# The expert stage's first two samples taken together, behind the tail of the first attention

## The diff under test

Between A and B:

- Steps 1 and 2 of stage B treat samples 0 and 1 together (step 1 their attention, step 2 their gates); each further sample comes one step earlier than before, and the chunks begin in step 3 instead of 4. Sample 1 gets buffers and PSUM banks of its own. B has one step fewer.
- The norms of samples 0 and 1 run behind steps 16 to 18 of stage A. `before_b` is no longer called by the four computing engines; waits on single signals of A take its place.
- ScalarE's 16 blocks of the weight split move into steps 7 to 14 of A; VectorE's blocks move behind A's steps 18 to 20 (first half) and into steps 1 and 2 of B (second half).
- In each of steps 1 and 2 of B, 13 matmuls of the identity with itself write 128 columns of bank 7, which nobody reads.

Between C and D:

- D's steps -4 to 1 run one for one behind C's steps 33 to 38, on each engine, in place of after C; `before_d` goes. D's own loop starts at step 2.

The core of the diff (ScalarE, VectorE and GpSimd are changed in the same way as TensorE where not shown):

```diff
-def pipeline(eng, lag, step, lead=0):
+def pipeline(eng, lag, step, lead=0, behind=None):
 
     for i in range(-lead, B + lag):
         step(Step(i))
-
-
-def pipeline_of_two_layers(eng, lag, step, lead):
+        if behind is not None:
+            behind(i)
+
+
+def pipeline_of_two_layers(lag, step, lead, next_from, next_step):
 
     for i in range(-lead, 2 * B + lag):
         step(Step(i, layers=2))
+        if i >= next_from[0]:
+            next_step(i - next_from[0] + next_from[1])
...
-        rrw = w_b[:, 512:1024]
+        rrw = w_b[:, 1024:1536]
         score_banks = [banks[k] for k in (1, 2, 4, 5)]
         LAG_A = 6
 
-        def pe_a(pe):
+        SPLIT_STEPS = range(7, 15)
...
+                if s.i in SPLIT_STEPS:
+                    act.wait_ge(in_b, 32)
+                    for j in (s.i - SPLIT_STEPS[0]) * 2, (s.i - SPLIT_STEPS[0]) * 2 + 1:
+                        half_, hi = (0, w1_hi) if j < SPLIT_BLOCKS else (NW, w2_hi)
+                        k = j % SPLIT_BLOCKS * DF0
+                        nc.scalar.activation(hi[:, k:k + DF0], pw[:, half_ + k:half_ + k + DF0], ACT.Copy)\
+                            .then_inc(split_hi, 1)
...
-        LAG_B = 5
+        LAG_B = 4
         W2_BEHIND, GATED_BEHIND = 3, 4
-        h_banks = [banks[k] for k in (1, 4, 5)]
+        h_banks = [banks[k] for k in (3, 4, 5)]
+        s_bank = [banks[4] if a == 1 else banks[1] for a in range(B)]
+        v_bank = [banks[5] if a == 1 else banks[2] for a in range(B)]
+        P_of = [w_b[:, 768:1280].rearrange("p (t n) -> p t n", t=NT) if a == 1 else P_b for a in range(B)]
+        PT_of = [w_b[:, 1280:1792].rearrange("p (c n) -> p c n", c=NT) if a == 1 else PT_b for a in range(B)]
+        at_of = [summed_flat[:, 3 * T:4 * T] if a == 1 else at_b for a in range(B)]
+        sums_of = [tiny_b[:, 7, :] if a == 1 else tiny_b[:, 2, :] for a in range(B)]
+        rc_of = [tiny_b[:, 4, :] if a == 1 else tiny_b[:, 3, :] for a in range(B)]
+        hT_of = [(hT if a % 4 < 2 else h2T)[:, a % 2, :] for a in range(B)]
+        own = [1 if a == 1 else 0 for a in range(B)]
...
+        def samples(i, lag):
+
+
+            first = [a for a in (0, 1) if i == lag]
+            return first or [a for a in (i - lag + 1,) if lag < i and a < B]
 
         def chunk_at(i, k, behind):
 
 
-            g = (i - 4) * SLOTS_S + k - behind
+            g = (i - 3) * SLOTS_S + k - behind
             return divmod(g, CHUNKS) if 0 <= g < PAIRS * CHUNKS else (None, None)
 
         def pair_done(i):
 
-            return (i - 6) // 2 if i % 2 == 0 and 0 <= i - 6 < B else None
+            return (i - 5) // 2 if i % 2 == 1 and 0 <= i - 5 < B else None
+
+        UNREAD = {4: 3, 10: 8, 13: 2}
...
-                n, a, o, r = sample(i), sample(i - 1), sample(i - 2), sample(i - 3)
+                norms, atts, outs, turned = (samples(i, lag) for lag in range(4))
+                if i == 1:
+                    pe.wait_ge(SA["og"], SA.n("og", B))
                 for k in range(SLOTS_S):
-                    if k == 1 and r is not None:
-                        pe.wait_ge(LB["h"], LB.n("h", i))
+                    for _ in range(UNREAD[k] if i < 3 and k in UNREAD else 0):
+                        nc.tensor.matmul(banks[7][:, 0:128], ident, ident, start=True, stop=True)
+                    for r in turned if k == 1 else ():
+                        pe.wait_ge(LB["h"], LB.n("h", i + 1))
                         pe.wait_ge(SB["gt"], SB.n("gt", r * 3 + 3))
-                        nc.tensor.transpose(banks[0][0:NT * E0, 0:128], gates_b[:, r % 2, :], ident)\
+                        nc.tensor.transpose(banks[0][0:NT * E0, own[r] * 128:own[r] * 128 + 128],
+                                            gates_b[:, r % 2, :], ident)\
...
+            def early(i):
+                if i == B + 2:
+                    pe.wait_ge(SA["sg"], SA.n("sg", B))
+                    for n in (0, 1):
+                        norm_transpose(pe, LB, 0, n, n, banks[0][:, n * T:(n + 1) * T])
+
+            def rest():
+                for i in range(1, B + LAG_B):
+                    step(i)
+            return early, rest
...
+        W1_BEHIND = (range(0, 2), range(2, 5), range(5, 8), ())
+        W2_ORDER = (0, 1, 3, 4, 5, 6, 7, 2)
+
+        def w1_rest(dve, blocks):
+
+            for j in blocks:
+                c = slice(j * DF0, (j + 1) * DF0)
+                dve.wait_ge(split_hi, j + 1)
+                nc.vector.tensor_tensor(out=w1_lo[:, c], in0=pw[:, c], in1=w1_hi[:, c].bitcast(fp32), op=ALU.subtract)\
+                    .then_inc(split_done, 1)
+
+        def w2_rest(dve, first):
+
+            for j in W2_ORDER[first:first + 2]:
+                dve.wait_ge(SA["wo"], SA.n("wo", B))
+                dve.wait_ge(split_hi, 2 * SPLIT_BLOCKS)
+                nc.vector.tensor_tensor(out=w2_lo[:, j * DF0:(j + 1) * DF0],
+                                        in0=pw[:, NW + j * DF0:NW + (j + 1) * DF0],
+                                        in1=w2_hi[:, j * DF0:(j + 1) * DF0].bitcast(fp32), op=ALU.subtract)\
+                    .then_inc(split_done, 1)
...
+                    if i < 3 and k in (5, 12):
+                        w2_rest(dve, 4 * (i - 1) + (0 if k == 5 else 2))
...
+            def early(i):
+                if i == B:
+                    dve.wait_ge(in_b, 32)
+                    nc.vector.tensor_scalar(bq_scaled, col(PACK_B, pb, "bq"), SCALE_B, None, ALU.mult)\
+                        .then_inc(prep_b, 1)
+                    dve.wait_ge(SA["x"], SA.n("x", 2))
+                    for n in (0, 1):
+                        norm_stats(dve, LB, 0, n, n, X)
+                if i == B + 1:
+                    for n in (0, 1):
+                        norm_apply(dve, LB, 0, n, n, X)
+                if i >= B + 2:
+                    w1_rest(dve, W1_BEHIND[i - B - 2])
...
-                    if k == 0 and i == 4:
+                    if k == 0 and i == 3:
...
+        D_FROM = (2 * B + 1, -4)
...
+            for b in range(2):
+                mod_rows_d(sp, b)
...
+        D_FIRST = 2 * B + LAG_C - D_FROM[0] + D_FROM[1]
...
+            def rest():
+                for i in range(D_FIRST, B + LAG_D):
+                    step(i)
+                    for g in slots_of(i):
+                        slot(g)
+                for g in range(6, SLOTS_D + 2):
                     slot(g)
-            for g in range(6, SLOTS_D + 2):
-                slot(g)
+            return step, rest
 
         def act_d(act):
             def exps(b, h):
...
-        def before_d(eng):
-            eng.wait_ge(SCX["x"], SCX.n("x", B))
-            eng.wait_ge(in_d, 32)
-            eng.wait_ge(prep_d, 2)
...
-            pe_a(pe)
-            before_b(pe)
-            pe_b(pe)
+            b_early, b_rest = pe_b(pe)
+            pe_a(pe, b_early)
+            b_rest()
             before_c(pe)
-            pe_c(pe)
-            before_d(pe)
-            pe_d(pe)
+            pe.wait_ge(in_d, 32)
+            pe.wait_ge(prep_d, 2)
+            d_step, d_rest = pe_d(pe)
+            pe_c(pe, d_step)
+            d_rest()
 
```

More of the change, by code:

```diff
@@ L460, in step, with act_a @@
                     ins.then_inc(SA["wo"], 1)
-            pipeline(pe, LAG_A, step)
-        def act_a(act):
+            pipeline(pe, LAG_A, step, 0, behind)
+        def act_a(act, behind):
             def step(s):
@@ L502, in step @@
                                          scale=modT[:, 1, at(b)], bias=modT[:, 0, at(b)]).then_inc(SA["hi"], 1)
-            pipeline(act, LAG_A, step)
+            pipeline(act, LAG_A, step, 0, behind)
         def modulation_rows(dve):
@@ L603, in step @@
                     modulation_rows(dve)
-            pipeline(dve, LAG_A, step)
+            pipeline(dve, LAG_A, step, 0, behind)
         def gated(dve, S, ready, b, p, half, bank):
@@ L638, in step @@
                     norm_rstd(pool, LA, 0, s.b(0), s.p(0))
-            pipeline(pool, LAG_A, step)
+            pipeline(pool, LAG_A, step, 0, behind)
         def sp_a(sp):
@@ L711, in step @@
                                                    start=True, stop=True)
                         ins.then_inc(SB["qk_mm"], 1)
[L713 removed]
+                    for a in atts if k == 4 else ():
                         pe.wait_ge(SB["qk"], SB.n("qk", a + 1))
                         for t in range(NT):
[L716 to L717 removed]
+                            ins = nc.tensor.matmul(s_bank[a][:, t * T:(t + 1) * T],
+                                                   qk[:, own[a], 0, t * 128:(t + 1) * 128],
+                                                   qk[:, own[a], 1, :], start=True, stop=True)
@@ L734, in step @@
                         ins.then_inc(SBP["fs"], 1)
-                    if k == 8 and o is not None:
-                        pe.wait_ge(SB["v"], SB.n("v", o + 2))
+                    for o in outs if k == 8 else ():
+                        pe.wait_ge(SB["v"], SB.n("v", max(o + 2, 3)))
```

(106 more changed lines are left out.)

238 lines of the change are left out of this document (136 added, 102 removed).

## What the kernel has to compute

```python
x = L0_attn_x                                      # (16, 256, 128)
h = _layernorm(x) * (1 + ca) + sa                  # stage A: retention, 4 heads
x = x + ga * _L0_attn_ref(h, ...)
h = _layernorm(x) * (1 + cb) + sb                  # stage B, the expert stage
q, k, v = h @ Wq + bq, h @ Wk + bk, h @ Wv + bv
h = h + softmax(q @ k.T * scale) @ v @ Wo + bo
gates = softmax(h @ Wg + bg)                       # 8 experts
hmid = relu(h @ W1[e] + b1)                        # 128 -> 512, for every expert
y = sum_e gates[e] * (hmid @ W2[e] + b2)
x = x + gb * (h + y)
...                                                # layer 2:
x = x + ga * _L1_attn_ref(...)                     # stage C: attention and MLP, twice
x = x + gb * _L1_ffn_ref(...)                      # stage D: attention, 8 experts and a shared one
```

## Baseline

| | |
|---|---|
| time, median of 3 runs (lowest to highest) | 1338.01 us (1337.31 to 1340.25) |
| profiled execution: its time / its span | 1338.95 us / 1337.2 us |
| mean granted TensorE clock over the span | 0.944 |
| PE busy | 1199.7 us (90%) |
| PEld busy | 985.6 us (74%) |
| DVE busy | 999.7 us (75%) |
| ACT busy | 944.3 us (71%) |
| POOL busy | 502.0 us (38%) |
| the chain that ended last, by engine | PE 71%, DVE 13%, issue 7%, ACT 6%, POOL 2%, DMA 1% |

### One profiled run, no edit

The page is one execution under the profiler, slowest core; times in us unless marked ns, Lnnn a source line. Parts: engine busy times, 40 slices in busy tenths (PEclk is TensorE's granted clock), DMA queues, the critical chain, the costliest instruction groups (busy, mean ns, idle before and its releaser), DMA issues.

```text
span 1337.2 us, 25349 instructions
## 1 busy us (share of the span) xinstructions
PE 1199.7 (90%) x7728; PEld 985.6 (74%) x7728; DVE 999.7 (75%) x2940; ACT 944.3 (71%) x2309; POOL 502.0 (38%) x669
## 2 busy tenths in 40 slices
PE   4999848999999999999588999999948999899997
PEld 2899736888888888888457778888745666778886
DVE  4788744777767767677589999999867887677675
ACT  1454344888888888888458788888836898566665
POOL 1355412232323323233544432222246661245555
PEclk7899955999999999999789999999988999999999
DMA  7000020211211212122100000000000000000000
GB/s 289 4 10 9 12 117 9 44 41 45 44 41 43 40 38 50 36 51 51 36 18 13 13 9 2 3 8 9 9 21 21 17 18 2 0 13 14 24 18 27
DMA packets 42614, 42.45 MB, mean 32 GB/s; under 512 B 4320, under 2 KB 41440, under 8 KB 42096
## 3 DMA queue, kind: packets, MB, share of 16 engines
q1 hardware_dynamic: 42480, 40.82, 11.4%
HBM read 38.48 MB, written 2.33 MB: 31 GB/s over the span
## 4 chain that ended last, share of the span: by engine, by line
PE 71%; DVE 13%; issue 7%; ACT 6%; POOL 2%; DMA 1%; POOLq 0%; DVEq 0%; ACTq 0%
PE bank L256 14%; PE bank L257 13%; PE bank L258 13%; PE bank L1133 4%; PE bank L1502 4%; PE bank L328 2%; PE bank L1066 2%; DVE w_d L1629 2%; PE bank L1078 2%; PE bank L1089 2%; PE bank L1143 1%; DVE xn L320 1%; DVE st L283 1%; PE bank L763 1%; PE bank L716 1%
## 5 line engine op out<-in xcount | busy, mean ns | idle before, releaser
L943 DVE TENSOR_TENSOR lo_b<-w_ab,hi_b 128x512 fp32r<-128x512 f32 x256 | 203.5, 797 | 119.6 <-ACT hi_b L854 117.9
L853 ACT ACTIVATE w_ab<-bank,pb 128x512 f32<-128x512 f32 x256 | 176.7, 690 | 48.6 <-PE bank L258 31.7
L963 POOL TENSOR_TENSOR summed_b<-summed_b,w_b 128x512 f32<-128x512 f32 x56 | 97.3, 1738 | 217.6 <-DVE w_b L936 217.6
L854 ACT ACTIVATE hi_b<-bank,pb 128x512 fp32r<-128x512 f32 x256 | 175.2, 685 | 0.0
L304 POOL TENSOR_TENSOR ve<-mv,epsilons 128x2 f32<-128x2 f32 x128 | 29.3, 229 | 302.5 <-DVE mv L287 302.3
L256 PE MATMUL bank<-xp_hi,w_hi 128*128 128x512 f32 x256 | 117.7, 460 | 0.0
L1840 POOL TENSOR_TENSOR w_a<-w_a 128x512 f32<-128x512 f32 x64 | 83.1, 1298 | 86.9 <-ACT w_a L1591 86.5
L256 PE MATMUL bank<-hi_b,w_hi 128*128 128x512 f32 x256 | 101.7, 397 | 0.0
L257 PE MATMUL bank<-xp_lo,w_hi 128*128 128x512 f32 x256 | 101.7, 397 | 0.0
L258 PE MATMUL bank<-xp_hi,w_lo 128*128 128x512 f32 x256 | 101.3, 396 | 0.0
L257 PE MATMUL bank<-lo_b,w_hi 128*128 128x512 f32 x256 | 100.8, 394 | 0.0
(11 more groups left out here) (254 smaller groups left out, 3561.9 us busy)
## 6 DMA issues: line engine op xcount, KB each, us to landing
G_b<-gates SPq DMA_DIRECT2D x128, 128.0 KB, 4.0
pw<-in_pw SPq DMA_DIRECT2D x1, 4096.0 KB, 14.1
gate<-modrow SPq DMA_DIRECT2D x64, 64.0 KB, 2.9
modb<-modrow SPq DMA_DIRECT2D x32, 128.0 KB, 2.9
X<-in_x SPq DMA_DIRECT2D x4, 512.0 KB, 10.9
out<-X SPq DMA_DIRECT2D x8, 256.0 KB, 2.8
pd<-in_pd SPq DMA_DIRECT2D x1, 1993.0 KB, 10.1
pa<-in_pa SPq DMA_DIRECT2D x1, 1921.5 KB, 10.4
```

The source lines that it names most:

```text
L853: nc.scalar.activation(r_b[:, g % 3, :], h_banks[g % 3][:, :], ACT.Relu, bias=bias)
L854: nc.scalar.activation(hi_b[:, c % 4, :], h_banks[g % 3][:, :], ACT.Relu, bias=bias)\
L943: nc.vector.tensor_tensor(out=lo_b[:, c % 4, :], in0=r_b[:, (m * CHUNKS + c) % 3, :], in1=hi_b[:, c % 4, :].bitcast(fp32), op=ALU.subtract)\
L963: nc.gpsimd.tensor_tensor(out=summed_b[m % 2], in0=src, in1=gated_b[:, e % 2, :], op=ALU.add).then_inc(SBP["s"], 1)
```

## Forecast, written ahead of the run

It took TensorE as full inside stages B and C and latency as the bound at the two joints; savings of 21 us and 12 us summed to 33 us, so 1305 us, range 1290 to 1320 us.

## Timing with the edit

The kernel now needs 1.5% less time.

| | before | changed |
|---|---|---|
| time, median of 4 runs (lowest to highest) | 1339.11 us (1337.31 to 1340.25) | 1318.76 us (1317.22 to 1321.44) |
| ratio, with its 95% interval | | 0.9851 (0.983 to 0.9873) |
| profiled execution: its time / its span | 1338.95 / 1337.2 us | 1321.44 / 1319.7 us |
| mean granted TensorE clock | 0.944 | 0.956 |

The change makes the kernel 20 us faster. The forecast was 33 us. The profiled execution of the changed kernel was the slowest of its four (1321.4 us; the others took 1317.2 to 1319.3).

What follows compares the result with a forecast made beforehand.

Steps and rivals of the forecast that it cites:

- The likeliest case: Whole kernel: 33 us saved, giving 1305 us; chances faster 0.95, same 0.02, slower 0.03.
- the first joint: Between A's last TensorE work and the first expert matmul of B: 55.2 us before, 21 us saving forecast.
- A's tail longer by 1 us: End of stage A: the extra work put there stretches it by 1 us.
- Double step 19 us, then 14 and 2.5: Start of B: double step 19 us, single step 14, opening of the next 2.5; 35.5 us remain.
- added 2 us for a chance of more: Start of B, clock at half speed: 2 us added for some chance that unread matmuls raise it.
- The unread matmuls may help: Start of B: they may not raise the half-speed clock, but fill gaps and cost little; 2 us for some chance.
- GpSimd waiting for weights whose transfer starts late: B's step 3: transfer starts only after the split; part of the strongest way to end slower, say 1345 us.
- The joint between C and D: From C's last Z to D's first scores: 18.4 us before, 12 us saving forecast.
- the whole 18.4 us: Between C's last Z and D's first scores: all its work goes behind C's last six steps.
- 6 us of stretch: C's last six steps: about 15 us of VectorE work enters them and lengthens them by 6 us.
- waits in program order: Both tails and the first chunks: VectorE on GpSimd's new work above all; strongest way to end slower, say 1345 us.

## Looking back

### Why the prediction held in direction and range, and missed its size

The forecast was 1305 us, 33 us less than before, within 1290 to 1320. Measured were 1318.8 against 1339.1 us, 20 us less. The likeliest case was 14 us off, at the edge of the range. That it stayed inside owes something to luck: two errors of about 5 us in the first joint cancelled, and without the one in our favour the time would have been about 1324 us (an estimate from the terms below).

**The main cause of the gain is the joint between A and B.** With D's leading steps put back behind C, so that only this joint was changed, the kernel took 1322.1 us against 1338.4: 16.4 us of the 20. The stretch from A's last matmul to the run of expert matmuls that the chain of waits credits fell from 55.2 to 30.3 us. The first norms, ScalarE's weight split and half of VectorE's ran under stage A instead, and stage B had one step fewer; what each is worth by itself was not measured. The forecast gave this joint 21 us; the trace shows 18.0 at the start of the expert matmuls and 16.3 at their end. Its terms were:

- *A's tail longer by 1 us.* Wrong: this is the mis-sized term of the first joint. The tail grew by 6.7 us (30.6 us for the last four samples, 23.9 before). In program order ScalarE waited for the early transposes of B ahead of sample 15's copy, which started at 169.0 us. With B's first evictions one step later it started at 163.7 and the tail took 27.8 us; kernels with the same stage A as the changed one took 28.9 to 30.6, so this order is worth 1.1 to 2.8 us. Then come VectorE's two blocks of the weight split (1.81 us), ahead of the product that the chain goes on with, and A's last product, which took 2.04 us at half clock and 1.14 before. The rest of the 6.7 us is not assigned.
- *Double step 19 us, then 14 and 2.5.* From 179.5 to 193.7 us the double step took 14.2; from there to the experts it took 16.1, forecast 16.5. TensorE ran the double step at full clock (1.00 from 185 us on), where the forecast had sized the pair's pieces by rows at 0.50 and added 2 us for a chance of more. Three pieces of the chain took 2.96, 1.74 and 1.74 us for the two samples; at the half-clock rate of the kernel before (2.09 us for one sample) they would have taken 4.2 each, an estimate of 6 us more. This error of 5 us in our favour hid most of the tail's. The step behind it gained nothing from the clock: 14.9 us at 1.00, where the two full steps before took 13.5 and 15.2 at 0.50. In the two steps together the chain holds 3.2 us of VectorE's second half of the weight split (L948), for which the forecast had no term.
- *The unread matmuls may help.* They hold the clock at 1.00, and without them it wavered between 0.63 and 1.00 and the second expert chunk started 2.8 us later against A's last output. But the kernel without them took 1317.6 us (1316.7 to 1321.0), the same as the 1318.8 with them (1317.2 to 1321.4). The clock rose at about 181 us without them too, after A's last product and the pair's projections.
- *GpSimd waiting for weights whose transfer starts late*, which the forecast named as a way to lose. It came, and was small. GpSimd waited 12.7 us for the transfer and halved the weights from 213.6 us on, among the first chunks; before, it did so from 218.7 us on, ahead of the run of chunks at 227.8. B's chunks took 1.7 us more than before. About 0.5 of that was lost by the fifth chunk, as TensorE ran the chunks at half clock for 3.4 us from the second one's start (2.3 before), and 1.3 by the thirteenth, where TensorE waited for a VectorE operation that GpSimd's halving had held up (see the last section). Without the unread matmuls that operation was held up less, TensorE did not wait, and B took 422.5 us as before (422.6).

**The joint between C and D was forecast at 12 us and brought 3.** Both joints together took 1318.8 us, the first alone 1322.1. This is the step that failed. Its gain was sized at the whole 18.4 us between C's last Z and D's first scores; 3.0 of them remain, so 15.3 were won. (In that stretch TensorE was idle, but the others weren't quite full, as the forecast read from one window: from 990 to 1005 us VectorE worked 13.4 of 15 us and GpSimd 11.8.) Its cost was taken as 6 us of stretch, on the ground that C's last steps have idle time for 15 us of VectorE work. C's last four samples took 12.3 us more, 34.9 in place of 22.6. There was idle time (VectorE worked 12.4 of the 25 us from 965 to 990 us in the kernel before), but not where the work was put: each engine runs its D step behind its C step, in order, and C's tail is one chain through all of them. Two places account for 9 of the 12 us. The split of D's weights stood ahead of C's own work in one step: with it at the start of C that step fell from 13.4 to 7.8 us and the kernel took 1312.7 us. And TensorE waited 4.6 us for D's first norm ahead of C's last product, which then ran at half clock: with TensorE's D steps after C the tail was 3.7 us shorter, as was the way to D's first scores. Adding up idle time of engines could not show either.

The forecast had named waits in program order as the strongest way to lose, of VectorE on GpSimd above all. Program order did cost, but mostly elsewhere. The two tails grew by 19 us (6.7 and 12.3). The runs assign 5.6 of them to D's weight split, on ScalarE and VectorE, 3.7 to TensorE's wait for D's first norm, and 1.1 to 2.8 to ScalarE's wait for B's transposes; the rest is open. It did not turn the sign.

What stays open: C's first part took 0.9 to 2.2 us more in every changed kernel, and no run tells why. How much pairing the samples brought, apart from hiding norms and splits, was not measured by itself. And two kernels that each mend one tail came out near 1312 us; together they weren't tried.

### What to carry to other kernels

When work of the next stage is put behind the last steps of this one, look at each engine's order: what does it wait for there, and what of the old stage stands behind that wait? The idle time of the tail said nothing about this here. Work that waits for nothing of the tail, such as a weight split, belongs where no chain runs; what needs another engine's fresh result belongs behind the old stage's last instruction on that engine. And price the matmuls of a latency-bound stretch at both clocks: here bringing two samples' work together went with the full clock, without any filler.

### What the runs showed of the hardware

A VectorE operation on two SBUF operands took nearly four times its usual time while GpSimd ran an operation of its own. VectorE's and GpSimd's list of the changed kernel:

```profile
213.59 1.50 POOL L2070 TENSOR_SCALAR pc<-pc 128x512 f32<-128x512 f32 x1 [12.74 <-DMA tab<-in_tab]
...
219.85 3.13 POOL L2074 TENSOR_SCALAR pd<-pd 128x1152 f32<-128x1152 f32 x1 [2.28 <-DMA rev<-in_rev]
...
220.69 2.59 DVE L1042 TENSOR_TENSOR lo_b<-w_ab,hi_b 128x512 fp32r<-128x512 f32 x1 [0.68 <-ACT hi_b L917]
```

The median of that line is 693 ns; this one took 2.59 us and ended at 223.28, 0.3 us after GpSimd's. The one without the unread matmuls shows 1.92 us in the same place, and that with D's split at C's start 2.73 us, on the chain. The GpSimd operation halves D's weights. It stands in the first step with chunks in both kernels, but the kernel before ran it at 222.58 us, ahead of the run of chunks at 227.81; the changed one, held up by the transfer, runs it among them, 10 us after their start at 209.76. TensorE's chain shows the gap a few chunks on: `issue` from 224.32 us and a wait until the VectorE piece that starts at 225.42. The kernel before had the same collision ahead of its chunks, where a product of VectorE on 128x16 took 2.23 us beside the same GpSimd operation, and 0.18 us otherwise. The Trainium skill, "SBUF — State Buffer", section "Who interferes with whom", states that a VectorE instruction with two SBUF inputs contends with a GpSimd instruction that reads SBUF, and that the order of issue decides which of them blocks. By that rule, the traces agree: 2.59 us beside 0.69 alone.

The wait does not always last as long as GpSimd's record. In the kernel without the unread matmuls the same line of VectorE started half a microsecond into a shorter operation of GpSimd and took its usual time:

```profile
213.46 1.50 POOL L2070 TENSOR_SCALAR pc<-pc 128x512 f32<-128x512 f32 x1 [13.59 <-DMA tab<-in_tab]
213.96 0.69 DVE L1042 TENSOR_TENSOR lo_b<-w_ab,hi_b 128x512 fp32r<-128x512 f32 x1 [0.46 <-ACT hi_b L917]
```

No run here tells what sets the length of the wait.

The granted clock also moved single executions of unchanged code. D, from its first scores to the end, took 325.6 to 329.5 us in seven profiled executions with practically the same code in it. Over its first 325 us the granted clock averaged 0.97 in the three that took 328.3 to 329.5 us, and 0.98 in the four that took 325.6 to 326.7.
